# The first body of a two-branch attention kernel: the norm's root ahead of the weights' low parts, and half of the row transfers issued by ScalarE's queue

### What is the reference?

```
x = layernorm(x)                                # (8, 512, 128)
out = x0 + linear_attention(x) + ffn(x)         # x0: the input
# ffn(x): h = x + attention(rmsnorm(x, g1)); return h + moe(rmsnorm(h, g2))
# attention: 16 query heads, 4 key heads, 64 wide
q = (x @ wq).reshape(b, t, HQ, K); k = (x @ wk).reshape(b, t, HKV, K)
q = q * cos + _neg_half(q) * sin                # rotary embedding, k likewise
scores = einsum(q, k); p = softmax(causal(scores) / sqrt(K)); out = p @ v
...
```

### Which lines change?

In the first body alone, VectorE multiplies the input by the norm's root before it makes the weights' low parts, and TensorE's wait for those parts moves from the transposes (`XG`) to the first projection (`Q0`). Of the row transfers of that body, two of every four swaps, two of every four query rows and the four `klo` transfers of the eight key rows are issued by ScalarE's queue; the steps' places in ScalarE's program are those of the list. The bodies after it are as before.

```diff
@@ SyncE
-for to in range(0, P, HD // 2):
+for to in range(0, HD if which == -1 else P, HD // 2):
     sp.dma_start(r_swap[...], r_sin[...]).then_inc(done, 16)
...
 sp.dma_start(qs[0:HD, a, :], row_h[0:HD, r, :]).then_inc(done, 16)
 sp.dma_start(qs[HD:P, a, :], row_l[0:HD, r, :]).then_inc(done, 16)
+if which != -1:
     sp.dma_start(qs[0:HD, o, :], row_l[HD:P, r, :]).then_inc(done, 16)
     sp.dma_start(qs[HD:P, o, :], row_h[HD:P, r, :]).then_inc(done, 16)
...
 sp.dma_start(kh[...], row_h[of, r, :]).then_inc(done, 16)
+if which != -1:
     sp.dma_start(klo[...], row_l[of, r, :]).then_inc(done, 16)
@@ TensorE
-if which == -1 and (kind, i) == ("XG", 0):
+if which == -1 and (kind, i) == ("Q", 0):
     pe.wait_ge(s_const, 1)
@@ ScalarE
+elif kind in ("Q", "K") and which == -1:
+    act.wait_ge(s_ed, at("ed", kind, rel, i))
+    ...
+    for to in range(HD, P, HD // 2):
+        act.dma_start(r_swap[...], r_sin[...]).then_inc(done, 16)
+elif kind == "QL" and which == -1:
+    act.wait_ge(s_low, at("low", kind, rel, i))
+    ...
+    act.dma_start(qs[0:HD, o, :], row_l[HD:P, r, :]).then_inc(done, 16)
+    act.dma_start(qs[HD:P, o, :], row_h[HD:P, r, :]).then_inc(done, 16)
+elif kind == "KL" and which == -1:
+    act.wait_ge(s_low, at("low", kind, rel, i))
+    ...
+    for a in range(2):
+        for to in (0, HD):
+            act.dma_start(klo[...], row_l[of, r, :]).then_inc(done, 16)
@@ VectorE
 elif kind == "LMR":
+    v.tensor_tensor(xg, xn, root("LM", rel, i), ALU.mult).then_inc(s_norm, 1)
     if which == -1:
         dve.wait_ge(s_load, 16 * NLOAD)
         v.tensor_copy(cb, c_all[:, 0:2 * P])
         dve.wait_ge(s_wsplit, 1)
         ...
         v.tensor_tensor(wlin_l, wlin, wlin_h, ALU.subtract).then_inc(s_const, 1)
-    v.tensor_tensor(xg, xn, root("LM", rel, i), ALU.mult).then_inc(s_norm, 1)
```

More of the change, by code:

```diff
@@ L589, in body @@
                         sp.dma_start(qs[HD:P, a, :].bitcast(F32), row_l[0:HD, r, :].bitcast(F32)).then_inc(done, 16)
-                        sp.dma_start(qs[0:HD, o, :].bitcast(F32), row_l[HD:P, r, :].bitcast(F32)).then_inc(done, 16)
-                        sp.dma_start(qs[HD:P, o, :].bitcast(F32), row_h[HD:P, r, :].bitcast(F32)).then_inc(done, 16)
+                        if which != -1:
+                            sp.dma_start(qs[0:HD, o, :].bitcast(F32), row_l[HD:P, r, :].bitcast(F32)).then_inc(done, 16)
+                            sp.dma_start(qs[HD:P, o, :].bitcast(F32), row_h[HD:P, r, :].bitcast(F32)).then_inc(done, 16)
                     elif kind == "KL":
@@ L600, in body @@
                                 sp.dma_start(kh[to:to + HD, 2 * i + a, :].bitcast(F32), row_h[of, r, :].bitcast(F32)).then_inc(done, 16)
-                                sp.dma_start(klo[to:to + HD, 2 * i + a, :].bitcast(F32), row_l[of, r, :].bitcast(F32)).then_inc(done, 16)
+                                if which != -1:
+                                    sp.dma_start(klo[to:to + HD, 2 * i + a, :].bitcast(F32), row_l[of, r, :].bitcast(F32)).then_inc(done, 16)
                     elif kind == "LYR" and b + 2 < B:
@@ L1153, in body @@
                                       .unsqueeze(1).to_broadcast([LH, LD, LD * T])).then_inc(s_vrep, 16)
+                    elif kind in ("Q", "K") and which == -1:
+                        act.wait_ge(s_ed, at("ed", kind, rel, i))
+                        r = turn_of(kind, i)
+                        done, _ = swapped(b, rel, kind, i)
+                        for to in range(HD, P, HD // 2):
+                            of = to ^ (HD // 2)
+                            act.dma_start(r_swap[to:to + HD // 2, r, :], r_sin[of:of + HD // 2, r, :]).then_inc(done, 16)
+                    elif kind == "QL" and which == -1:
+                        act.wait_ge(s_low, at("low", kind, rel, i))
+                        r = turn_of("Q", i)
+                        done, _ = in_rows(b, rel, "Q", i)
+                        o = (2 * i + 1) % NQ
+                        act.dma_start(qs[0:HD, o, :].bitcast(F32), row_l[HD:P, r, :].bitcast(F32)).then_inc(done, 16)
+                        act.dma_start(qs[HD:P, o, :].bitcast(F32), row_h[HD:P, r, :].bitcast(F32)).then_inc(done, 16)
+                    elif kind == "KL" and which == -1:
+                        act.wait_ge(s_low, at("low", kind, rel, i))
+                        r = turn_of("K", i)
+                        done, _ = in_rows(b, rel, "K", i)
+                        for a in range(2):
+                            for to in (0, HD):
+                                of = slice(a * HD, (a + 1) * HD)
+                                act.dma_start(klo[to:to + HD, 2 * i + a, :].bitcast(F32), row_l[of, r, :].bitcast(F32)).then_inc(done, 16)
                     elif kind in ("QH", "KH"):
@@ L1381, in body @@
                     elif kind == "LMR":
+                        v.tensor_tensor(xg[:, :, :], xn[:, :, :], root("LM", rel, i), ALU.mult).then_inc(s_norm, 1)
+                        own = (s_norm, at("norm", *step))
                         if which == -1:
@@ L1390, in body @@
                             v.tensor_tensor(wlin_l[:, :], wlin[:, :], wlin_h[:, :], ALU.subtract).then_inc(s_const, 1)
-                        v.tensor_tensor(xg[:, :, :], xn[:, :, :], root("LM", rel, i), ALU.mult).then_inc(s_norm, 1)
-                        own = (s_norm, at("norm", *step))
                     elif kind == "XN":
```

### Where does the old version spend its time?

The page is one execution under the profiler, slowest core; times in us unless marked ns, Lnnn a source line. Parts: engine busy times, 40 slices in busy tenths (PEclk is TensorE's granted clock), DMA queues, the critical chain, the costliest instruction groups (busy, mean ns, idle before and its releaser), DMA issues. The chain is left out here.

```text
span 1026.7 us, 19789 instructions
## 1 busy us (share of the span) xinstructions
PE 880.3 (86%) x6123; PEld 656.1 (64%) x6123; DVE 818.3 (80%) x1861; ACT 627.7 (61%) x1792; POOL 646.9 (63%) x691
## 2 busy tenths in 40 slices
PE   2298999899989899999899989998999889846882
PEld 1176767666767577677677766776777667624652
DVE  4278879999889989998799879996999778826442
ACT  2166767676667568766677667766776667423340
POOL 1356975787669755885489538954796377311635
PEclk9589999999999999999899989999999989979897
DMA  4565466645674347335724482357335642241500
GB/s 154 127 177 142 139 175 166 153 125 152 170 174 123 99 125 184 82 92 131 170 64 101 108 193 63 82 128 170 76 82 120 154 100 52 89 139 32 145 26 22
DMA packets 67400, 123.33 MB, mean 120 GB/s; under 512 B 14642, under 2 KB 25012, under 8 KB 66016
## 3 DMA queue, kind: packets, MB, share of 16 engines
q1 hardware_dynamic: 59264, 86.14, 33.8%
q10 hardware_dynamic: 1680, 17.83, 7.8%
q0 software_dynamic: 6352, 18.09, 5.1%
HBM read 30.51 MB, written 20.64 MB: 50 GB/s over the span
## 5 line engine op out<-in xcount | busy, mean ns | idle before, releaser
L1113 ACT ACTIVATE p_area<-bank,negm 128x128 f32<-128x128 f32 (+3 forms) x512 | 272.0, 533 | 153.8 <-DVE negm L1322 148.5
L1322 DVE TENSOR_REDUCE negm<-bank 128x1 f32<-128x128 f32 (+3 forms) x512 | 237.6, 476 | 34.6 <-PE bank L896 31.7
L894 PE MATMUL bank<-kh,qs 128*128 128x128 f32 (+3 forms) x512 | 203.7, 398 | 59.0 <-ACT p_area L1113 39.8
L1125 ACT ACTIVATE pt<-bank 128x384 f32<-128x384 f32 (+1 forms) x384 | 203.1, 529 | 38.8 <-PE bank L909 37.5
L909 PE MATMUL bank<-c_all,p_area 128*128 128x128 f32 x1280 | 209.7, 280 | 0.2
L685 POOL TENSOR_TENSOR rot<-rot,r_swap 128x512 f32<-128x512 f32 x80 | 106.8, 1335 | 140.6 <-DMA r_swap<-r_sin 128.5
L895 PE MATMUL bank<-klo,qs 128*128 128x128 f32 (+3 forms) x512 | 169.2, 330 | 0.0
L894 PEld LDWEIGHTS bank<-kh,qs 128*128 128x128 f32 x512 | 100.2, 196 | 88.6 <-ACT p_area L1113 54.6
L922 PE MATMUL bank<-pt,v 128*64 128x512 f32 (+3 forms) x1024 | 152.0, 439 | 0.0
L909 PEld LDWEIGHTS bank<-c_all,p_area 128*128 128x128 f32 x1280 | 143.5, 145 | 6.3 <-issue 1.0
L896 PE MATMUL bank<-cb 128*128 128x128 bf16 x512 | 120.1, 235 | 0.0
(11 more groups left out here) (219 smaller groups left out, 1646.9 us busy)
## 6 DMA issues: line engine op xcount, KB each, us to landing
r_swap<-r_sin SPq DMA_DIRECT2D x320, 64.0 KB, 2.0
qs<-row_h SPq DMA_DIRECT2D x128, 128.0 KB, 2.3
qs<-row_l SPq DMA_DIRECT2D x128, 128.0 KB, 2.4
lin_area<-v_rows ACTq DMA_DIRECT2D x8, 2048.0 KB, 14.2
sorted_rows<-empty_row POOLq DMA_DIRECT2D x44, 258.0 KB, 3.5
kh<-row_h SPq DMA_DIRECT2D x64, 128.0 KB, 2.4
klo<-row_l SPq DMA_DIRECT2D x64, 128.0 KB, 2.5
p_area<-sorted_rows SPq DMA_DIRECT2D x28, 129.0 KB, 2.1
```

The source lines that it names most:

```text
L894: nc.tensor.matmul(bk[:, 0:w], tile(qs[:, n % NQ, :], qt), kh[:, n // G, 0:w], start=True, stop=False)
L1113: nc.scalar.activation(prob[:, n % NH, QOFF[qt]:QOFF[qt] + w], score_bank[scored(b, rel, n, qt)][:, 0:w], ACT.Exp, bias=negm[:, n % NH, qt ...
L1125: nc.scalar.activation(pt[:, n % NH, POFF[js[0]]:POFF[js[0]] + w], turn_bank[(n * 3 + piece) % 2][:, 0:w], ACT.Copy).then_inc(s_p, 1)
L1322: v.tensor_reduce(negm[:, n % NH, qt:qt + 1], score_bank[scored(b, rel, n, qt)][:, 0:(qt + 1) * P], AX.X, ALU.max, negate=True).then_inc(s ...
```

### How fast was the old version?

| | us |
|---|---|
| median of 3 runs | 1032.72 (1030.84 to 1032.9) |
| the profiled execution's own time | 1028.55 |
| its span in the trace | 1026.7 |

### What happened to the run time?

The edit cost 0.81% of the run time.

The changed kernel took 1040.69 us (median of 9 runs, 1032.53 to 1046.81) beside 1030.84 us (9 runs, the three of the table above among them, 1026.53 to 1037.13) for the kernel before: a ratio of 1.0081, 95% interval 1.0051 to 1.0112. By the ratio it is 8.4 us slower, where 7 us faster was forecast.

The account below looks back on a forecast made before the run. The start-up body was taken as bound by a chain of short dependent steps, no engine at its throughput limit. Savings of 3.4 and 6.8 us (10.2), less 3 to 4, left about 7: 1032.7 - 7 = 1025.7 us, range 1021 to 1030.5.

Parts of the forecast that it names:

- the norm's root and its product move ahead of the weights' low parts: Start-up body, before the first projection: with the root first, `xg_l` starts at 16.4 us instead of 19.81, saving 3.4 us.
- halved issue: First body, between first projection and first scores: 24 row-transfer issues halved save 2.5 + 5.0 - 0.7 = 6.8 us.
- ScalarE's waits: Just behind the first scores: ScalarE waits for swap data and issues transfers, delaying exponentials and score banks; 3 to 4 us back.
- what is saved ahead of the scores reaches the end: From the scores on TensorE is mostly busy, so earlier savings reach the end, less what is given back; about 7 us.
- The way in which the forecast could fail: First two heads: ScalarE's waits hold TensorE up by more than 10.2 us, giving about 1035 us; chance of slower 0.08.

### Why was the prediction wrong?

The main cause of the loss is three steps of the first body: the swaps of the projections `Q3` and `Q4` (the transfers that exchange the halves of each head) and the transfers of `Q2` to the rows that the scores read. The change puts half of their issues into ScalarE's program, among the first exponentials. Given back to SyncE alone, with all else of the change kept, they turn a loss of 8.4 us (ratio 1.0081) into a gain of 5.9 us (0.9943); put on ScalarE alone, in the kernel before, they cost 13.8 us (1.0134, interval 7 to 20 us). Both ways they are worth about 14 us.

Point by point:

- That the norm's root and its product move ahead of the weights' low parts and save 3.4 us: right. The first projection started at 17.25 us in place of 20.65.
- That halved issue saves 6.8 us ahead of the first score: half right. It saved 3.7 (7.1 in all at the first score). The first two sets of swaps gave 2.2 us of the 2.5 expected, and the Q rows and the next swap 1.6 of 1.8. The eight K rows gave nothing: from their first issue to the score that waits for them they took 6.93 us issued by one queue (37.84 to 44.77) and 6.96 us by two (30.71 to 37.67). One MB in 6.9 us is 150 GB/s; the DMA engines' busy share over that stretch, second number from the right in the two rows below, rose from 0.75 to 0.90, with `Q1`'s rows now moving at the end of it. From issue to landing one of these transfers took 2.3 us (median) before; after the change it took 3.4 us for `kh` and 4.0 for `klo`. So what the issuing saved, the moving took longer; the busy share points to the engines that move the rows, and no run tests it alone.

The stretch of the K rows in the kernel before:

```profile
37.80:44.80 7.00, 0.03 (x1) 0.06 (x1) 0.00 (x0) 0.63 (x1) 2.52 (x2) 0.50 0.75 178
```

and in the changed kernel:

```profile
30.70:37.70 7.00, 0.03 (x1) 0.07 (x1) 1.29 (x2) 0.63 (x1) 2.52 (x2) 0.50 0.90 225
```

The Trainium skill (DMA: Bandwidth & Descriptors, section Issuing engines are not separate DMA queues) says that transfers started by different engines run on the same 16 DMA engines and interleave, so that a second issuer saves only the time of issuing. The trace agrees for the K rows: 6.93 us became 6.96.

- That ScalarE's waits give 3 to 4 us of it back: this is the step that failed. The mechanism was named, the size was not 3 to 4 but 14 us. The forecast counted the delay of the exponentials, at about half its size, and stopped there. The runs show this in its place:
  1. ScalarE was held up three times. The first exponential came 5.1 us behind the first score in place of 1.2, and TensorE, with three score banks, stood idle twice for 2.0 us. The lead over the kernel before, 7.1 us at the first score, was 5.6 us behind the first of the three steps, 3.2 behind the second, and gone behind the third: the first exponential of head 2 ran at 55.54 us, before at 55.97. With the three steps given back that lead stayed between 7.1 and 7.5 us, and head 2 began at 48.85. With the store of `v_rows` moved behind the swaps of `K1` in both kernels, so that no broadcast is issued among those swaps, the three steps cost about 10 us (1.0032 beside 0.9934). By the start of head 2, before any of body 0, they had cost 6.7 us, about twice what was forecast for them.
  2. The clock stayed at 1.2 GHz longer: to about 60.6 us, against about 41.6 with the three steps given back and the store moved. What this costs is not separated from the stalls. With the store alone moved, and the same stalls, the clock rose at about 50.8 us, and head 2 began at 55.26, only 0.3 us sooner.
  3. In body 0, the body behind the first, the 2 MB broadcast of `lin_area` was issued among the swaps of `K1`. The last of these landed at 81.7 us in place of 71.2, and TensorE waited 7.67 us. With the store that the broadcast waits for put behind the swaps in that body, the changed kernel's ratio fell from 1.0081 to 1.0032: about 5 us, with intervals that overlap.

- That what is saved ahead of the scores reaches the end: right where it was not given back. With the three steps on SyncE 7.1 us were gained at the first score and 5.9 (interval 2.6 to 9.2) in the whole time.
- The way in which the forecast could fail, ScalarE's waits holding TensorE up through banks and the slow clock, was put at about 1035 us, with a small chance. As to the waits and the banks it was what happened, and the loss was larger, since the new order of the broadcast was not seen; with the store moved in body 0 the changed kernel took 1034.38 us. In the kernel before the broadcast was issued 0.1 us behind the last of `K1`'s swaps; so close an order should have been read as one that any shift can turn.

What stays open is what the overtaking costs by itself. The move of the store that takes it away puts another wait in its place, since ScalarE's next exponential then waits for the later store: 4.0 us in body 0 of the changed kernel, 6.0 with the three steps given back as well, and 31.1 us over all bodies of the kernel before (3.9 without the move). So the unchanged times, where the three steps had been given back (0.9934 beside 0.9943) and in the kernel before with the store moved in every body (0.9996; the changed kernel came level with it, 0.9994), do not show that the overtaking is free. The one execution traced with the three steps given back and the store left in place, the slowest of ten, had the overtaking too. The root's part was not run alone; its 3.4 us are read from the traces.

### What carries over to other kernels?

A queue that belongs to a computing engine issues in that engine's program order: a transfer whose data comes late holds up every instruction behind it, so give such an engine only transfers whose data is there before its own next work could start. Price every such issue by itself, with the wait for its data, and look at the order of the later transfers too: three of them, priced here at 3 to 4 us, had cost 6.7 us by the start of head 2 and 14 in the whole time. An edit that takes one wait away can put another in the same program, so read the waits of the edited kernel before calling the first one free. Before halving the issue of a block of transfers, see how busy the DMA engines already are there: on the K rows 0.75 became 0.90 and no time was saved.

### What did the runs show of the hardware?

- TensorE was busy for the whole of 50 to 60 us in the changed kernel (10.00 of 10 us) and still had the clock of 1.2 GHz; it rose at about 60.6. In the kernel that differs only by the store moved in body 0, with the same first body, it rose at about 50.8. With the three steps given back to SyncE and the store moved it rose at about 41.6, 4.4 us after the first score.
- ScalarE's queue issues somewhat more slowly than SyncE's: four `klo` rows in 3.35 us beside four `kh` rows in 2.78 at the same time.
- Of four swaps of 64 KB (the median of all swaps is 2.0 us from issue to landing) the first landed after 2.8 us; the others, beside a 2 MB broadcast that another queue issued among them, landed 11.9 to 13.6 us after their issue, the last of them about 0.7 us after the end of the broadcast.
